# Message layer with features on the partitions, its product turned back by TensorE

## The diff under test

The outer product is one matmul of 512 columns with the weights stationary, so its result has features on the partitions. The bias is then one number per partition and is added in ScalarE's copy; the bias matmuls go. The rows are picked by one matmul of 512 columns, transposed as well. VectorE's product goes in place into `mout`, TensorE turns it back with four transposes into the bank of the outer product (`back2`), and ScalarE copies the result into the ring (`place_rows`). Within a half TensorE's order becomes inner product of the next half, cells, the turn back of the half before, rows of the next half, outer product. At the start the second bias is laid out as a column, and four semaphores of the set-up become two.

```diff
@@ -748,24 +749,40 @@
 
             def copy_m(m, s):
                 act.wait_ge(m_mm, m + 3)
-                act.wait_ge(msg_ok[1], m + 7)
-                nc.scalar.activation(mout[:, s], BANK[2 + s][:, :], ACT.Copy).then_inc(m_cp, 1)
+                act.wait_ge(back_mm, m + 1)
+                nc.scalar.activation(mout[:, s], BANK[2 + s][:, :], ACT.Identity, bias=BCOL[:, :]).then_inc(m_cp, 1)
+
+            def place_rows(n, c):
+
+                j, s = c // 2, c % 2
+                if s == 0:
+                    act.wait_ge(rows_out[j], 16 * GT * n + 16)
+                    apart(act)
+                act.wait_ge(back_mm, 8 * n + c + 3)
+                nc.scalar.activation(ring2[:, j, 4 * s:4 * s + 4, 0:FEAT],
+                                     BANK[2 + s][:, :].rearrange("p (t f) -> p t f", t=4), ACT.Copy).then_inc(msg_ok[1], 1)
 
             nq = scatter_rounds(act)
             for s in range(2):
                 act.wait_ge(row_out[s], stored(3, s))
             with act.Fori(0, nq) as q:
-                def turn2(n, is_last):
+                def turn2(n, is_first, is_last):
                     for c in range(2 * IG):
                         if c + 1 < 2 * IG or not is_last:
                             silu2(8 * n + c + 1, (c + 1) % 2)
+                        if c:
+                            place_rows(n, c - 1)
+                        elif not is_first:
+                            place_rows(n - 1, 2 * IG - 1)
                         copy_m(8 * n + c, c % 2)
 
                 n0 = q * ITS
                 silu2(8 * n0, 0)
-                with act.Fori(0, ITS - 1) as i:
-                    turn2(n0 + i, False)
-                turn2(n0 + ITS - 1, True)
+                turn2(n0, True, False)
+                with act.Fori(0, ITS - 2) as i:
+                    turn2(n0 + i + 1, False, False)
+                turn2(n0 + ITS - 1, False, True)
+                place_rows(n0 + ITS - 1, 2 * IG - 1)
 
             degree_roots(0)
             root(3)
...
@@ -858,6 +875,8 @@
                     step(v.scalar_tensor_tensor(out=b2f, in0=rest, scalar=res("rowm")[:, part:part + 1], in1=b2f,
                                                 op0=ALU.mult, op1=ALU.add))
                 step(v.tensor_copy(B2S[:, k, :], b2f))
+            step(v.tensor_tensor(b2f, early_w("b2b"), res("ident"), ALU.mult))
+            step(v.tensor_reduce(BCOL[:, :], b2f, AX.X, ALU.add))
 
             step(v.tensor_scalar(res("ew"), res("ew"), float(CENTERS) ** 0.5, None, ALU.mult))
             v.tensor_scalar(res("woa")[32:64, :], res("woa")[32:64, :], 3.0 ** -0.5, None, ALU.mult).then_inc(s_ew, 1)
...
@@ -1326,14 +1345,9 @@
                             if 2 * j + s < 2 * IG - 1:
                                 match_half(j + s, 1 - s)
                         m = 2 * (4 * n + j) + s
-                        if s == 0:
-                            v.wait_ge(rows_out[j], 16 * GT * n + 16)
-                            apart(v)
                         v.wait_ge(m_cp, m + 3)
                         v.wait_ge(rows_mm, m + 5)
-                        v.tensor_tensor(ring2[:, j, 4 * s:4 * s + 4, 0:FEAT],
-                                        mout[:, s].rearrange("p (t f) -> p t f", t=4),
-                                        BANK[4 + s][:, :].rearrange("p (t f) -> p t f", t=4), ALU.mult).then_inc(msg_ok[1], 1)
+                        v.tensor_tensor(mout[:, s], mout[:, s], BANK[4 + s][:, :], ALU.mult).then_inc(product_ok, 1)
                         if j % 2 == 0 and s == 0:
                             places(n, e, j // 2)
                         if with_cells:
...
@@ -1674,22 +1688,24 @@
             def outer2(n, q):
                 m, s = 8 * n + q, q % 2
                 pe.wait_ge(c_ok, m + 3)
-                pe.wait_ge(m_cp, m + 1)
+                pe.wait_ge(msg_ok[1], m + 7)
+                mm(BANK[2 + s][:, :], res("w2t"), hs2[:, s, :], start=True, stop=True).then_inc(m_mm, 1)
+
+            def back2(n, q):
+
+                m, s = 8 * n + q, q % 2
+                pe.wait_ge(product_ok, m + 3)
                 for t in range(4):
-                    to = BANK[2 + s][:, 128 * t:128 * t + 128]
-                    mm(to, hs2[:, s, 128 * t:128 * t + 128], res("w2t"), start=True, stop=False)
-                    last = bias_mm(to, 1)
-                last.then_inc(m_mm, 1)
+                    last = nc.tensor.transpose(BANK[2 + s][:, 128 * t:128 * t + 128], mout[:, s, 128 * t:128 * t + 128], ident)
+                last.then_inc(back_mm, 1)
 
             def rows2(n, q):
                 m, j, s = 8 * n + q, q // 2, q % 2
                 if s == 0:
                     pe.wait_ge(pick_ok, 4 * n + j + 1)
-                pe.wait_ge(msg_ok[1], m + 7)
-                for t in range(4):
-                    last = mm(BANK[4 + s][:, 128 * t:128 * t + 128], pick[0:W, j % 2, 128 * (4 * s + t):128 * (4 * s + t + 1)],
-                              twin[0:W, j % 2, :], start=True, stop=True)
-                last.then_inc(rows_mm, 1)
+                pe.wait_ge(product_ok, m + 1)
+                mm(BANK[4 + s][:, :], twin[0:W, j % 2, :], pick[0:W, j % 2, 512 * s:512 * s + 512],
+                   start=True, stop=True).then_inc(rows_mm, 1)
 
             def cell_sums(cu, k, s, bank=6, adds=2):
 
...
@@ -1703,18 +1719,24 @@
                                   start=(c == 0), stop=(c == 2))
                 last.then_inc(cell_mm, 1)
 
-            def turn2(q, h, i, is_last, with_cells):
+            def turn2(q, h, i, is_last, with_cells, is_first=False):
                 n = ITS * q + SPAN * h + i
                 for c in range(2 * IG):
                     after = (n, c + 1) if c + 1 < 2 * IG else (n + 1, 0)
                     more = c + 1 < 2 * IG or not is_last
                     if more:
                         inner2(*after)
-                    outer2(n, c)
+                    if with_cells:
+                        cell_sums(units_done(q, h) + 4 * (i - 1) + c // 2, c // 2 % 2, c % 2)
+                    if c:
+                        back2(n, c - 1)
+                    elif not is_first:
+                        back2(n - 1, 2 * IG - 1)
                     if more:
                         rows2(*after)
-                    if with_cells:
-                        cell_sums(units_done(q, h) + 4 * (i - 1) + c // 2, c // 2 % 2, c % 2)
+                    outer2(n, c)
+                if is_last:
+                    back2(n, 2 * IG - 1)
 
             def span2(q, h, is_last):
                 turn2(q, h, 0, False, False)
```

More of the change, by code:

```diff
@@ L111, in gnn_kernel @@
         CW = sb("CW", [P, 128])
-        B2S = sb("B2S", [P, 2, 128], bf16)
+        B2S = sb("B2S", [P, 1, 128], bf16)
+        BCOL = sb("BCOL", [P, 1])
         ONES = sb("ONES", [P, 128], bf16)
@@ L228, in gnn_kernel @@
         chain = sem("chain")
-        s_gmin, s_gall, s_dmax, s_dall, s_nr = (sem(n) for n in ("s_gmin", "s_gall", "s_dmax", "s_dall", "s_nr"))
+        s_part, s_all, s_nr = (sem(n) for n in ("s_part", "s_all", "s_nr"))
         s_cmm, s_cok, s_ew = sem("s_cmm"), sem("s_cok"), sem("s_ew")
@@ L260, in gnn_kernel @@
         zero_out = sem("zero_out")
-        pick_ok, rows_mm, m_cp = (sem(n) for n in ("pick_ok", "rows_mm", "m_cp"))
+        pick_ok, rows_mm, m_cp, product_ok, back_mm = (sem(n) for n in ("pick_ok", "rows_mm", "m_cp", "product_ok", "back_mm"))
         srcc_in = [sem(f"srcc_in{h}") for h in range(2)]
@@ L287, in gnn_kernel @@
                    (h1_mm, 1), (h1_ok, 1), (h2_mm, 1), (h2_ok, 1), (w_mm, 1), (c_mm, 4), (c_ok, 2), (m_mm, 2),
-                   (prod_ok, 2), (rank_ok, 1), (rt_ok, 1), (rank_mm, 2), (rows_mm, 4), (m_cp, 2), (idx_ok, 2),
+                   (prod_ok, 2), (rank_ok, 1), (rt_ok, 1), (rank_mm, 2), (rows_mm, 4), (m_cp, 2), (product_ok, 2), (back_mm, 2), (idx_ok, 2),
                    (cell_mm, 4), (cell_add, 2), (keep_ok, 2)]
@@ L533, in _ @@
         def _(pool):
[L534 to L537, removed]
+            pool.wait_ge(s_part, 1)
+            pool.partition_all_reduce(base, gmin, P, MAX).then_inc(s_all, 1)
+            pool.wait_ge(s_part, 2)
+            pool.partition_all_reduce(dmax[:, 1:2], dmax[:, 0:1], P, MAX).then_inc(s_all, 1)
             nr = rounds(pool)
@@ L816, in _ @@
             v.tensor_reduce(gmin, DREL[:, :].rearrange("p (g t) -> p g t", t=GT), AX.X, ALU.min, negate=True)\
-             .then_inc(s_gmin, 1)
-            v.wait_ge(s_gall, 1)
+             .then_inc(s_part, 1)
+            v.wait_ge(s_all, 1)
             step(v.tensor_scalar(base, base, -1.0, None, ALU.mult))
@@ L823, in _ @@
             step(v.tensor_copy(ADDR[:, :], ADDR0[:, :]))
-            v.tensor_reduce(dmax[:, 0:1], DREL[:, :], AX.X, ALU.max).then_inc(s_dmax, 1)
-            v.wait_ge(s_dall, 1)
+            v.tensor_reduce(dmax[:, 0:1], DREL[:, :], AX.X, ALU.max).then_inc(s_part, 1)
+            v.wait_ge(s_all, 2)
             v.wait_ge(s_early, 16)
@@ L850, in _ @@
```

(7 more changed lines are left out.)

## The program it belongs to

```python
Wxh = x @ Wl.T + bl
m = rbf @ W0.T
m = silu(m @ W0.T + b0) @ W2.T + b2     # rbf: 200000 x 128
msg = m * Wxh[j]                        # j = destination, sorted
agg = segment_sum(msg, i, num_segments=12500)   # i = source, unsorted
h = x + agg
```

## Where the time went without the edit

| | before |
|---|---|
| median of 3 runs | 10805.07 us |
| the profiled execution, its time | 10808.91 us |
| its span | 10806.8 us |
| PE busy | 7178.3 us (66%) |
| DVE busy | 4692.7 us (43%) |
| ACT busy | 1524.4 us (14%) |
| POOL busy | 7568.5 us (70%) |
| silu, one (ACT, 128x512) | 687 ns |
| copy out of PSUM, one (ACT, 128x512) | 597 ns |
| product, one (DVE, 128x512) | 685 ns |
| granted TensorE clock from 4900 to 6400 us | 0.94 |

### Profiler output for the unedited kernel

The page is one execution under the profiler, slowest core; times in us unless marked ns, Lnnn a source line. Parts: engine busy times, 40 slices in busy tenths (PEclk is TensorE's granted clock), DMA queues, the critical chain, the costliest instruction groups (busy, mean ns, idle before and its releaser), DMA issues.

```text
span 10806.8 us, 143341 instructions
## 1 busy us (share of the span) xinstructions
PE 7178.3 (66%) x40894; PEld 5878.5 (54%) x40894; DVE 4692.7 (43%) x10809; ACT 1524.4 (14%) x2652; POOL 7568.5 (70%) x7880
## 2 busy tenths in 40 slices
PE   6788888878888888778888883444444443333334
PEld 3455555557777777667777772444444433333333
DVE  5555555566666666545555556333333331110112
ACT  3111111121111111422222222000000010000001
POOL 0777777757777777477777770777777757777775
PEclk9666666678988898889999996555555555555555
DMA  6222222223333333346666653222222222222222
GB/s 242 64 62 62 61 62 62 61 69 78 76 77 78 78 75 80 98 154 192 191 192 189 193 185 101 53 53 53 53 53 53 53 60 53 53 53 53 53 53 66
DMA packets 663456, 971.43 MB, mean 90 GB/s; under 512 B 275916, under 2 KB 470796, under 8 KB 663150
## 3 DMA queue, kind: packets, MB, share of 16 engines
q0 software_dynamic: 251008, 515.91, 17.5%
q1 hardware_dynamic: 412224, 453.38, 14.6%
q10 hardware_dynamic: 144, 1.32, 0.0%
HBM read 729.64 MB, written 240.34 MB: 90 GB/s over the span
## 4 chain that ended last, share of the span: by engine, by line
POOL 52%; issue 21%; PE 14%; DMA 6%; DVE 5%; DVEq 1%; POOLq 1%; ACT 1%; ACTq 0%; SPq 0%
POOL WORK L607 47%; POOL cells L560 5%; PE BANK L1557 3%; PE BANK L1702 3%; DMA WORK<-tab,IDX 2%; PE BANK L1690 2%; PE BANK L1680 2%; DMA cells<-WORK,IDX 1%; PE BANK L1672 1%; PE BANK L1511 1%; PE BANK L1512 1%; DMA tab<-WORK 1%; PE BANK L1526 1%; DMA A<-cells 1%; DVE A L1247 0%
## 5 line engine op out<-in xcount | busy, mean ns | idle before, releaser
L607 POOL DMA_INDIRECT WORK<-tab,IDX x6272 | 5950.8, 949 | 2273.5 <-issue 2185.6
L1557 PE MATMUL BANK<-WORK 128*128 128x80 f32 x9408 | 2067.9, 410 | 2487.3 <-DMA WORK<-tab,IDX 2487.1
L1557 PEld LDWEIGHTS BANK<-WORK 128*128 128x128 f32 x9408 | 1955.7, 316 | 2719.6 <-issue 2228.0
L560 POOL DMA_INDIRECT cells<-WORK,IDX x1568 | 1544.8, 985 | 502.7 <-issue 459.5
L997 DVE TENSOR_TENSOR A<-A,BANK 128x80 f32 x784 | 185.7, 237 | 2682.1 <-PE BANK L1557 2573.9
L1631 PEld LDWEIGHTS BANK<-WORK 128*128 128x128 f32 x6272 | 840.1, 210 | 449.8 <-DVE WORK L1183 287.5
L1631 PE MATMUL BANK<-WORK 128*128 128x80 f32 x6272 | 839.0, 292 | 224.6 <-DVE WORK L1183 224.1
L1610 PE MATMUL BANK<-B2S,ONES 128*128 128x128 bf16 x3136 | 711.3, 227 | 0.0
L979 DVE TENSOR_TENSOR WORK<-BANK,DREL 128x640 f32<-128x640 f32 x784 | 636.5, 817 | 47.5 <-DVE BANK L1201 23.7
L1690 PE MATMUL BANK<-A 80*128 80x128 f32 x3136 | 475.5, 298 | 267.4 <-DVE A L1247 267.4
L1680 PEld LDWEIGHTS BANK<-R,A 128*128 128x128 f32 x3136 | 527.1, 199 | 225.3 <-issue 208.5
(11 more groups left out here) (221 smaller groups left out, 8815.6 us busy)
## 6 DMA issues: line engine op xcount, KB each, us to landing
A<-cells SPq DMA_DIRECT2D x140, 975.0 KB, 5.8
WORK<-tab,IDX POOLq DMA_INDIRECT x6272, 2.5
A<-in_rbf SPq DMA_DIRECT2D x196, 512.0 KB
tab<-WORK SPq DMA_DIRECT2D x100, 512.0 KB, 2.6
cells<-WORK SPq DMA_DIRECT2D x50, 780.0 KB, 6.2
A<-drow_d SPq DMA_DIRECT2D x196, 160.0 KB
tab<-WORK SPq DMA_DIRECT2D x100, 256.0 KB, 2.3
cells<-WORK,IDX POOLq DMA_INDIRECT x1568
```

The costliest lines, as they stand in the source:

```text
L560: pool.indirect_dma_start(cells, bass.IndirectOffsetOnAxis(IDX[:, j // 2, c:c + 1], 0), ring2[:, j, t, :], None).then_inc(rows_out[j], 16)
L607: pool.indirect_dma_start(ring[:, j, t, :], None, tabs[p], bass.IndirectOffsetOnAxis(IDX[:, j // 2, c:c + 1], 0))\
L1557: last = mm(BANK[4 + j % 2][:, 0:W], ring[:, j, t, :], sel[:, j % 2, t, :], start=(t == 0), stop=(t == GT - 1))
```

## On the chip

The kernel now needs 5.5% more time.

The changed kernel takes 11404.63 us (median of 4 runs, 11398.16 to 11410.02), the one before 10805.68 us beside it: ratio 1.0552, 95% interval 1.0539 to 1.0565. It is 599 us slower, far outside the range of 10790 to 10950 us.

What follows compares the result with a forecast made beforehand. The prediction took GpSimd's DMAs, 5.15 us a half, as the pace. Added waits gave 6 x 19 - 16 - 5 x 8 = 58 us, lowered to 45 as pessimistic: 10850 us, between 10790 and 10950.

Steps and rivals of the forecast that it cites:

- GpSimd sets the pace, so less work elsewhere can bring almost nothing: In the message layer, GpSimd issues one indirect DMA each 1.289 us, 5.15 us for the four of a half.
- TensorE's work alone still fits: TensorE's work in a half with cells: 4.75 us before, 4.92 after on average, against GpSimd's 5.15 us.
- The turn back and the pick put waits into TensorE's order: Turn back needs VectorE's product, outer product needs the pick; with index arithmetic between, 3.8 us pass from product to pick.
- The walk's loss of 19 us a span: In the message layer, waits in TensorE's new order lose 19 us over the 40 halves with cells of a span.
- a lead of 16 us: In the message layer, a lead of some 16 us takes up the first loss, subtracted once from 6 x 19 us.
- 8 us a span given back by plain turns: Halves without cells take about 4.65 us and win back lead: 8 us a span, counted five times.
- the walk of four halves through the new order: Following TensorE's new order through four halves with cells: about 22.5 us, 5.62 a half against 5.15, in 240 halves.
- ScalarE's copy (0.60 us): ScalarE's copy of the outer product, taken at 0.60 us in the sequence rows, outer product, copy, product, turn back.

## Review

### Why the prediction was wrong

The main cause of the 599 us: the change also moves TensorE's cell sums from the end of a half to between inner and outer product. All cell sums share one PSUM bank, and VectorE empties it (the add) only after the half's product, so outer product, copy, product, add, cells, turn back, rows and the next outer product became one circle with nothing to overlap. It took 10.03 us for a half that includes the index arithmetic and 7.7 us on average, against the 5.15 us of GpSimd's four DMAs. With that one call moved back to the end and all else of the change kept, the kernel took 10923.31 us (ratio 1.0104 in place of 1.0552). With the order kept and only VectorE's add put ahead of its product, it took 11027.65 us (ratio 1.0181), and TensorE's 404.7 us of waits on the add were gone. The kernel before, with nothing changed but this call moved early, took 11078.22 us (ratio 1.0239). The 0.8 points between the first two of these runs are not attributed by a run; with VectorE's add put first, TensorE waited longer for the 0/1 matrices of the cells (129.0 us against 54.5).

Point by point:

- "GpSimd sets the pace, so less work elsewhere can bring almost nothing": right. With the cells last and VectorE making the 0/1 matrix of the rows (the pick) ahead of its index arithmetic, a kernel with all the rest of the change took 10800.29 us, ratio 0.9991 with an interval that holds 1: freed of its harmful waits, the change brings nothing that can be measured.
- "TensorE's work alone still fits", 4.92 us a half: right in its terms. In the trace after, rows to outer product and outer to inner product go 0.86 us from start to start, and four transposes take 0.66 us (0.67 was forecast).
- "The turn back and the pick put waits into TensorE's order": right, and it is the smaller part. With the cells last, TensorE waited 163.1 us of 1600 for the pick. Making the pick ahead of the index arithmetic took the time from 10923.31 to 10800.29 us. This part cost 113 us where the prediction had 45 to 58, and called its waits pessimistic. The walk's loss of 19 us a span was right: with the cells last a span took 307.2 us against 288.1, and six such losses are 115 us. What did not come are the gains set against it, a lead of 16 us, which no row showed, and 8 us a span given back by plain turns.
- The step that failed is the walk of four halves through the new order, "22.5 us, 5.62 a half against 5.15". I let the cell sums wait for their 0/1 matrices alone and put at nothing that they also wait for the add of the half before, since one bank is all they have. That wait is the second line of `cell_sums`, the function whose call the diff moves. As long as the cells came last it cost nothing, and the trace before shows no such wait, so the rows could not warn of it. With it, a half with cells takes (388.8 - 16 x 5.15) / 40 = 7.7 us, if the 16 plain halves of a span still go at GpSimd's pace; steady turns with cells in the trace, 61.5 us for 8 halves, say the same. With the cells last the same sum gives 5.6, the walk's figure.
- The walk also took every matmul at its duration of before. TensorE has the same 36190 matmuls in the change and in the kernel with the cells last and the pick early, yet is busy 7394.4 us in the one and 7191.1 in the other. Most of the 203 us between them go with the granted clock, which from 4900 to 6400 us was 0.89 in the one and 0.96 in the other: TensorE was busy 334 us longer at half speed by the trace's clock records, so an estimate is 167 of the 203 us. After one wait of 2.5 us the clock stood at 0.50 of full speed, the lower of the two levels (1.2 GHz), and the inner product (L1686) took 1.91 us in place of 1.02:

```profile
5508.16 2.08 PE L1707 MATMUL BANK<-A 80*128 80x512 f32 x2 [2.50 <-DVE A L1266]
...
5511.74 1.91 PE L1686 MATMUL BANK<-A,CW 128*128 128x512 f32 x2
...
5579.90 1.02 PE L1686 MATMUL BANK<-A,CW 128*128 128x512 f32 x2
```

The two stretches around them show both levels (us, busy of PE, PEld, DVE, ACT, POOL, PEclk, DMA share, GB/s):

```profile
5508.00:5512.00 4.00, 3.83 (x5) 1.77 (x6) 0.11 (x1) 0.02 (x1) 3.09 (x4) 0.50 0.16 50
...
5579.00:5581.00 2.00, 1.92 (x5) 0.57 (x3) 0.09 (x1) 0.73 (x2) 0.14 (x1) 1.00 1.01 372
```

The Trainium skill, "TensorE: Matmul & The Clock Gate", "HAM oscillation — how this bites in real kernels", describes a loop in which each wait for a DMA is followed by matmuls at the lower clock, in every turn. The trace shows the like after a wait for VectorE, with 1.91 us against 1.02 for the same instruction.

- "ScalarE's copy (0.60 us)": it became 0.687 us with the bias in it, 0.09 us more on the circle, a small miss.

The forecast of slower was right in its direction; its size was less than a tenth of what came, 45 us for 599.

### What to carry to other kernels

When a change moves a call within an in-order engine, list every wait that the call carries, the ones that never showed in the profile too, and follow each back to the engine that ends it: a wait costs nothing only as long as enough work stands between. A buffer held once instead of twice (here one PSUM bank for all cell sums) fixes an order; put its user as far behind the other engine's release as it will go, or move the release forward. And when all engines show idle time and none is full, look for a circle in the chain of waits before looking for work to save.

### What the runs showed of the hardware

- Moving one operand of VectorE's comparison from PSUM to SBUF slowed another engine. With both operands in SBUF, the comparisons (1.35 and 0.95 us, as long as before) held up GpSimd's overlapping indirect DMA. First the kernel with the operand in SBUF, then the kernel before, with it in PSUM:

```profile
5315.46 1.35 DVE L1308 TENSOR_TENSOR A<-WORK,A 128x1152 f32<-128x1152 f32 x1
...
5315.97 1.67 POOL L561 DMA_INDIRECT cells<-WORK,IDX  x1 [0.30 <-issue]
```

```profile
5522.27 1.36 DVE L1289 TENSOR_TENSOR A<-BANK,A 128x1152 f32<-128x1152 f32 x1 [0.68 <-issue]
...
5522.88 0.96 POOL L560 DMA_INDIRECT cells<-WORK,IDX  x1 [0.30 <-issue]
```

The Trainium skill, "SBUF — State Buffer", "Who interferes with whom", says that a VectorE instruction with two SBUF inputs contends with a GpSimd instruction that reads SBUF. The trace agrees: 1.67 us against 0.96. Where the DMA also overlapped the pick ahead of the comparison, it took 2.56 us, and 1.31 in the kernel before, so the pick seems to slow it as well.

- As one matmul of 512 columns each, rows and outer product took 0.86 us from start to start, as the inner product does, against about 0.95 and 1.27 for four matmuls of 128 columns (the latter with the bias). So the change saved TensorE about 0.50 us a half, and the four transposes (0.66 us) spent a little more than that.
